# Six edge steps a batch in place of seven in a four-layer graph network, with four hand-overs of all engines replaced by single waits

**Trace summary.** The page is one execution under the profiler, slowest core; times in us unless marked ns, Lnnn a source line. Parts: engine busy times, 40 slices in busy tenths (PEclk is TensorE's granted clock), DMA queues, the critical chain, the costliest instruction groups (busy, mean ns, idle before and its releaser), DMA issues. The chain is left out here.

```text
span 1410.1 us, 21982 instructions
## 1 busy us (share of the span) xinstructions
PE 1159.3 (82%) x4881; PEld 571.2 (41%) x4936; DVE 1073.1 (76%) x2078; ACT 889.6 (63%) x1340; POOL 719.6 (51%) x796
## 2 busy tenths in 40 slices
PE   3456466999999999999999659999676888788876
PEld 2355353333333333333333336544362333333333
DVE  5799776788888888888887566333463999999997
ACT  2344366777777777777775347533385777777774
POOL 3467665788788888878887332076422011111110
PEclk9777778999999999999999879999798999999999
DMA  8311113554544445455552000000002343433342
GB/s 229 90 48 41 48 42 96 175 179 166 179 167 174 171 172 174 167 178 164 176 170 106 1 0 1 0 0 0 0 0 57 94 117 113 121 104 119 113 119 80
DMA packets 102642, 146.30 MB, mean 104 GB/s; under 512 B 18404, under 2 KB 57512, under 8 KB 102568
## 3 DMA queue, kind: packets, MB, share of 16 engines
q1 hardware_dynamic: 99592, 140.92, 31.2%
q10 hardware_dynamic: 2976, 4.59, 1.2%
HBM read 107.29 MB, written 38.17 MB: 103 GB/s over the span
## 5 line engine op out<-in xcount | busy, mean ns | idle before, releaser
L1552 PE MATMUL PS<-WORK,WT 128*128 128x512 f32 x448 | 220.9, 616 | 0.2 <-DVE WORK L964 0.2
L964 DVE SCALAR_TENSOR_TENSOR WORK<-PS,COLB,WORK 128x1024 f32<-128x1024 f32 x112 | 143.8, 1284 | 82.6 <-PE PS L1552 81.7
L1278 ACT ACTIVATE WORK<-PS,COLB 128x1024 f32<-128x1024 f32 x112 | 124.8, 1115 | 128.7 <-PE PS L1577 128.7
L1734 PE MATMUL PS<-WORK 128*128 128x512 bf16 x553 | 141.1, 387 | 60.7 <-ACT PS L1401 55.4
L699 POOL TENSOR_TENSOR WORK<-WORK 128x512 f32<-128x512 f32 x112 | 142.3, 1271 | 88.1 <-DVE WORK L964 88.1
L1137 DVE SCALAR_TENSOR_TENSOR WORK<-PS,WORK 128x1024 f32<-128x1024 f32 x112 | 136.9, 1222 | 27.6 <-PE PS L1734 16.8
L1238 ACT ACTIVATE WORK<-X,STAT 128x128 f32<-128x128 f32 (+1 forms) x256 | 105.6, 486 | 76.7 <-DVE STAT L893 75.8
L969 DVE TENSOR_TENSOR WORK<-PS,WORK 128x1024 f32<-128x1024 f32 x112 | 137.2, 1225 | 13.5 <-PE PS L1563 2.0
L1563 PE MATMUL PS<-WORK 128*128 128x512 bf16 x544 | 137.0, 382 | 2.2 <-POOL WORK L685 0.6
L651 POOL TENSOR_TENSOR STAT<-STAT,COLB 128x4 f32<-128x4 f32 (+1 forms) x64 | 64.8, 1012 | 143.9 <-DVE STAT L883 143.9
L1406 ACT COPY WORK<-PS 128x1024 f32<-128x1024 f32 x112 | 113.1, 1010 | 33.5 <-PE PS L1753 32.9
(11 more groups left out here) (222 smaller groups left out, 2265.6 us busy)
## 6 DMA issues: line engine op xcount, KB each, us to landing
WORK<-neighbour_squares SPq DMA_DIRECT2D x112, 512.0 KB, 3.8
one_hots<-WORK SPq DMA_DIRECT2D x112, 256.0 KB, 2.8
WORK<-one_hots SPq DMA_DIRECT2D x112, 256.0 KB, 2.6
WORK<-adj_dram SPq DMA_DIRECT2D x32, 256.0 KB, 3.1
WORK<-neighbour_parts SPq DMA_DIRECT2D x448, 3.0 KB
out_dram<-X SPq DMA_DIRECT2D x16, 256.0 KB, 2.9
late_maps<-WORK SPq DMA_DIRECT2D x16, 192.0 KB
WORK<-late_maps SPq DMA_DIRECT2D x32, 64.0 KB, 1.9
```

Of the source, the lines that this page charges most:

```text
L964: nc.vector.scalar_tensor_tensor(M[w], bank(3, 2), b2c, GS, ALU.add, ALU.mult).then_inc(s_l1["prod"], 1)
L1278: nc.scalar.activation(SP[w], bank(1, 2).rearrange("p (g e) -> p g e", g=2), ACT.Exp, bias=b1c)\
L1552: last = mm(bank(3 + g), WT[:, W2, :], SP[w][:, g, :], start=True, stop=True)
L1734: last = mm(bank(2 * u + g), g4(QPARTS[v][:, w], (q // 3) * 2 + g), OHB[u][:, g * GC:(g + 1) * GC], start=False, stop=True, skip_group_che ...
```

**Starting point.**

- median of three runs: 1412.58 us (1409.35 to 1414.33)
- profiled execution's own time: 1411.92 us
- span of its profile: 1410.1 us
- busy: TensorE matmul / weight load: 1159.3 us (82%) / 571.2 us (41%)
- busy: VectorE / ScalarE / GpSimd: 1073.1 us (76%) / 889.6 us (63%) / 719.6 us (51%)
- DMA moved: 146.30 MB, mean 104 GB/s

**Reference program.**

```python
def _L1_gnn_ref(r, e, A, W1, b1, W2, b2, Wa, Wd1, bd1, Wd2, bd2):
    diff = e[:, :, :, None] - offsets
    g = jnp.exp(coeff * diff * diff)
    h = ssp(jnp.einsum('bijg,fg->bijf', g, W1) + b1)
    Wf = jnp.einsum('bijf,gf->bijg', h, W2) + b2
    rf = jnp.einsum('bjd,fd->bjf', r, Wa)
    Am = A[:, :, :, None]
    Wf = Wf * Am
    y = jnp.einsum('bjf,bijf->bif', rf, Wf * Am)
    y = ssp(jnp.einsum('bif,df->bid', y, Wd1) + bd1)
    return jnp.einsum('bid,ed->bie', y, Wd2) + bd2
...
def _L3_gnn_ref(x, adj, W, b):
    W1, W2 = (W[:d], W[d:])
    p = jnp.einsum('bnd,do->bno', x, W1 - W2)
    q = jnp.einsum('bnd,do->bno', x, W2)
    pre = p[:, :, None, :] + q[:, None, :, :] + b
    h = jax.nn.relu(pre) * adj[..., None]
    return jnp.max(h, axis=2)
...
h = jnp.maximum(_layernorm(x, axis=-1), 0.0)
x = x + _L0_gnn_ref(h, adj, L0_gnn_W, L0_gnn_b)
h = jnp.maximum(_layernorm(x, axis=-1), 0.0)
x = x + _L1_gnn_ref(h, adj, adj, ...)
h = jnp.maximum(_layernorm(x, axis=-1), 0.0)
x = x + _L2_gnn_ref(h, adj, ...)
h = jnp.maximum(_layernorm(x, axis=-1), 0.0)
x = x + _L3_gnn_ref(h, adj, L3_gnn_W, L3_gnn_b)
```

**Modification.** A node now has 10 plain slots and 64 virtual nodes a graph; the rest of a node's neighbours (up to 22 in all) go, four at a time, to up to three virtual nodes. A plain step takes two slots of all four graphs, five such steps and one for the virtual nodes make a batch: six steps. The lists search 24 largest values of every node in place of 16 and no longer sort the virtual nodes; they make three one-hot maps a batch in place of one, 64 columns a graph in place of 32. In the first edge stage one product with the sum of the maps brings the virtual nodes back, in the second three products, one for each map, with a maximum after each.

Four waits of all engines for all (first layer to the next, then the three between the first edge stage's output, messages, gates and the way into the second edge stage) become waits for single counts, and the first steps of a following stage are issued between the last ones of the stage before. The first loads, parts and transposes of the second edge stage are issued ahead of its own wait. 

```diff
 GB = 4
 G = B // GB
 GC = GB * D
-NS = 12
-NS3 = 20
-NL = NS3 - NS
-KEEP = 16
-ROWS = 24
-VG = N // GB
-STEPS = 7
+NS = 10
+CHUNKS = 3
+NL = 4
+NS3 = NS + CHUNKS * NL
+KEEP = 24
...
+                    total = VT[c % 3][:, VR:2 * VR]
+                    chunk = [PC[c % 2][:, k * VR:(k + 1) * VR] for k in range(CHUNKS)]
+                    pool.wait_ge(s_ls["ptl"], c + 1)
+                    pool.wait_ge(s_vm[c % 3], c // 3 * 80)
+                    nc.gpsimd.tensor_tensor(total, chunk[0], chunk[1], ALU.add).then_inc(s_ls["psum"], 1)
+                    pool.wait_ge(s_ls["psum"], 2 * c + 1)
+                    nc.gpsimd.tensor_tensor(total, total, chunk[2], ALU.add).then_inc(s_ls["psum"], 1)
...
-                    two = slots(M[w], q, 0, 2)
-                    nc.gpsimd.tensor_tensor(two, two, slots(M[w], q, 2, 4), ALU.add).then_inc(s_l1["half"], 1)
-                    pool.wait_ge(s_l1["half"], j + 1)
-                    pool.wait_ge(s_l1["fold"], due(j))
-                    total = SUM.rearrange("p (g i) -> p g i", g=2)
-                    if q % 3 == 0 and q < 6:
-                        nc.gpsimd.tensor_tensor(total, one(M[w], q), other(M[w], q), ALU.add).then_inc(s_l1["fold"], 1)
-                    elif q < 6:
-                        first = one(M[w], q)
-                        nc.gpsimd.tensor_tensor(first, first, other(M[w], q), ALU.add).then_inc(s_l1["quarter"], 1)
-                        pool.wait_ge(s_l1["quarter"], T * 5 + q - q // 3)
-                        out = (total if q % 3 == 1 else
-                               Y[:, bass.ds(T * GC + (q // 3) * 256, 256)].rearrange("p (g i) -> p g i", g=2))
+                    total = by4(SUM)
+                    if q < STEPS - 1:
+                        first, second = (plain(M[w])[:, :, h, :] for h in range(2))
+                    if q == 0:
+                        pool.wait_ge(s_l1["fold"], due(j))
+                        nc.gpsimd.tensor_tensor(total, first, second, ALU.add).then_inc(s_l1["fold"], 1)
+                    elif q < STEPS - 1:
+                        nc.gpsimd.tensor_tensor(first, first, second, ALU.add).then_inc(s_l1["half"], 1)
+                        pool.wait_ge(s_l1["half"], T * 5 + q)
+                        pool.wait_ge(s_l1["fold"], due(j))
+                        out = total if q < STEPS - 2 else by4(Y[:, gsl(T)])
                         nc.gpsimd.tensor_tensor(out, total, first, ALU.add).then_inc(s_l1["fold"], 1)
                     else:
-                        v2, v4 = (virtual(M[w])[:, :, lo:lo + 2, :] for lo in (0, 2))
-                        nc.gpsimd.tensor_tensor(v2, v2, v4, ALU.add).then_inc(s_l1["quarter"], 1)
-                        pool.wait_ge(s_l1["quarter"], T * 5 + 5)
+                        first, second = (virtual(M[w])[:, :, h * 2:h * 2 + 2, :] for h in range(2))
+                        nc.gpsimd.tensor_tensor(first, first, second, ALU.add).then_inc(s_l1["half"], 1)
+                        pool.wait_ge(s_l1["half"], T * 5 + 5)
                         pool.wait_ge(s_l1["vt"], due(T))
-                        nc.gpsimd.tensor_tensor(VS.rearrange("p (q r) -> p q r", q=GB), one(M[w], q), other(M[w], q), ALU.add)\
-                          .then_inc(s_l1["fold"], 1)
+                        pool.wait_ge(s_l1["fold"], due(j))
+                        nc.gpsimd.tensor_tensor(VS.rearrange("p (q r) -> p q r", q=GB), virtual(M[w])[:, :, 0, :],
+                                                virtual(M[w])[:, :, 1, :], ALU.add).then_inc(s_l1["fold"], 1)
...
+                    for r in range(3):
+                        for q in range(GB):
+                            left = REST[r - 1][q] if r else g4(adj, q)
+                            nc.vector.max(top[:, q, r * 8:(r + 1) * 8], left).then_inc(s_ls["max"], 1)
+                        if r < 2:
+                            dve.wait_ge(s_ls["max"], 12 * b + 4 * r + 4)
+                            for q in range(GB):
+                                left = REST[r - 1][q] if r else g4(adj, q)
+                                nc.vector.match_replace(REST[r][q], top[:, q, r * 8:(r + 1) * 8], left, 0.0)\
+                                  .then_inc(s_ls["rep"], 1)
+                            dve.wait_ge(s_ls["rep"], 8 * b + 4 * r + 4)
+                    dve.wait_ge(s_ls["max"], 12 * b + 12)
...
+                    nc.vector.tensor_tensor(PC[u].rearrange("p (b r) -> p b r", b=LATE),
+                                            IOTAC[:, :].rearrange("p (a r) -> p a r", a=1).to_broadcast([128, LATE, VG]),
+                                            rl.rearrange("p (b a) -> p b a", a=1).to_broadcast([128, LATE, VG]),
                                             ALU.is_equal).then_inc(s_ls["ptl"], 1)
-                if active(d, G):
-                    u = d % 2
-                    dve.wait_ge(s_ls["tv"], d + 1)
-                    dve.wait_ge(s_ls["tr"], due(d - 1))
-                    dve.wait_ge(s_ls["lkept"], due(d - 1))
-                    for r in range(3):
-                        left = TV[u] if r == 0 else RESTV[r - 1]
-                        if r:
-                            dve.wait_ge(s_ls["lrep"], 2 * d + r)
-                        nc.vector.max(LT[u][:, r * 8:(r + 1) * 8], left).then_inc(s_ls["lmax"], 1)
-                        if r < 2:
-                            dve.wait_ge(s_ls["lmax"], 3 * d + r + 1)
-                            nc.vector.match_replace(RESTV[r], LT[u][:, r * 8:(r + 1) * 8], left, 0.0)\
-                              .then_inc(s_ls["lrep"], 1)
...
-            with_lists(layer0, 3, lists, EARLY, FIRST1)
-            dve.drain().then_inc(s_phase, 1)
-            dve.wait_ge(s_phase, 10)
-
+            with_lists(layer0, 0, lists, EARLY, FIRST1)
 
             def norm1(t, u):
                 if active(t, G):
                     ln_stats(1, t, u)
                 if active(t - 1, G):
                     ln_shift(1, t - 1)
-            with_lists(norm1, 1, lists, FIRST1, LAST, EXTRA)
+            norm1(0, 0)
+            layer0(G, 0)
+            norm1(1, 1)
+            layer0(G + 1, 1)
+            layer0(G + 2, 0)
+            lists(FIRST1)
+            with_lists(norm1, 1, lists, FIRST1, LAST, EXTRA, 2)
...
-                        if q < 6 and q % 3:
+                        if 0 < q < STEPS - 1:
                             nc.vector.tensor_tensor(M[0], M[0], M[1], ALU.max).then_inc(s_l3["run"], 1)
-                        if q % 3 == 2:
-                            dve.wait_ge(s_l3["run"], T * 4 + (q - q // 3))
-                            two = slots(M[0], q, 0, 2)
-                            nc.vector.tensor_tensor(two, two, slots(M[0], q, 2, 4), ALU.max).then_inc(s_l3["half"], 1)
-                            dve.wait_ge(s_l3["half"], T * 4 + (q // 3 + 1))
-                            dve.wait_ge(s_l3["max"], due(T - 1))
-                            nc.vector.tensor_tensor(YT[v][:, (q // 3) * 256:(q // 3 + 1) * 256]
-                                                    .rearrange("p (g i) -> p g i", g=2), one(M[0], q), other(M[0], q),
+                        if q == STEPS - 2:
+                            dve.wait_ge(s_l3["run"], T * 4 + 4)
+                            dve.wait_ge(s_l3["max"], due((T - 1) * 3))
+                            nc.vector.tensor_tensor(by4(YT[v]), plain(M[0])[:, :, 0, :], plain(M[0])[:, :, 1, :],
                                                     ALU.max).then_inc(s_l3["fold"], 1)
-                        if q == 6:
-                            two = slots(M[1], q, 0, 2)
-                            nc.vector.tensor_tensor(two, two, slots(M[1], q, 2, 4), ALU.max).then_inc(s_l3["half"], 1)
-                            dve.wait_ge(s_l3["half"], T * 4 + 3)
-                            v2, v4 = (virtual(M[1])[:, :, lo:lo + 2, :] for lo in (0, 2))
-                            nc.vector.tensor_tensor(v2, v2, v4, ALU.max).then_inc(s_l3["half"], 1)
-                            dve.wait_ge(s_l3["half"], T * 4 + 4)
+                        if q == STEPS - 1:
+                            first, second = (virtual(M[1])[:, :, h * 2:h * 2 + 2, :] for h in range(2))
+                            nc.vector.tensor_tensor(first, first, second, ALU.max).then_inc(s_l3["half"], 1)
+                            dve.wait_ge(s_l3["half"], T + 1)
                             dve.wait_ge(s_l3["vt"], due(T))
-                            nc.vector.tensor_tensor(VS.rearrange("p (q r) -> p q r", q=GB), one(M[1], q), other(M[1], q),
-                                                    ALU.max).then_inc(s_l3["fold"], 1)
+                            nc.vector.tensor_tensor(VS.rearrange("p (q r) -> p q r", q=GB), virtual(M[1])[:, :, 0, :],
+                                                    virtual(M[1])[:, :, 1, :], ALU.max).then_inc(s_l3["fold"], 1)
...
-                    if q == 5 and active(T - 1, G):
-                        dve.wait_ge(s_l3["un"], T)
```

(170 more changed lines are left out.)

458 lines of the change are left out of this document (205 added, 253 removed).

**Predicted.** The first edge stage, with TensorE busy, was taken to bound the kernel. The terms summed as 1412 - 80 (first edge stage) - 28 (second) + 32 (lists) - 27 (hand-overs) = 1309 us, range 1278 to 1345 us.

**After the run.** The edit saved 5.2% of the run time.

The changed kernel takes 1337.3 us, median of four runs (1336.96 to 1339.71), beside 1410.96 us (1408.78 to 1414.33) for the kernel before on the same chip: a ratio of 0.948, 95% interval 0.9455 to 0.9504. The gain is 74 us; 103 us were forecast.

What follows compares the result with a forecast made beforehand.

Steps and rivals of the forecast that it cites:

- 80 us gained in the first edge stage: First edge stage: one step of seven dropped in 16 batches, 83 us, less about 3 us for wider untangling and second transpose.
- 28 us in the second: Second edge stage, bound by VectorE: 1.9 us net less a batch, 30 us in sixteen, counted as 28 us.
- 27 us at the hand-overs: Hand-overs between stages: 8 us saved into the second edge stage and 5 us at each of four others.
- 32 us lost in the lists: Lists: 1.6 us more a batch for searches and a wider compare; with other engines' work and longer tail, plus 32 us.
- five terms: Hand-overs: 8 us saved into the second edge stage, 5 us at each of the four others, summed as minus 27 us.
- The main cause of the gain: First edge stage bounds the kernel, TensorE busy 554.80 of 579 us; one step fewer in each batch gives minus 80 us.
- The step's price: First edge stage: 112 steps in 579 us, 5.17 us each, with a step's columns left unchanged.
- The step that failed: Second edge stage: VectorE bound, 227.51 of 241 us; its net loss of 1.9 us a batch becomes 28 us gained.
- The way to slower: Plain steps' 256-column products pay full weight loads, 103 us, and lists cost twice the count: about 1440 us; slower, chance 0.04.

**Why the forecast had the direction right and promised too much.**

The forecast was 1309 us: 80 us gained in the first edge stage, 28 us in the second, 27 us at the hand-overs, and 32 us lost in the lists. The kernel went from 1411 us to 1337.3 us, inside the range given (1278 to 1345 us), but 28 us above the likeliest time. Of these 28 us some 17 us are the second edge stage, 8 us the price of a step of the first, and the rest the hand-overs, whose five terms add up to 28 us and not to the 27 us of the sum.

**The main cause of the gain holds.** The first edge stage became 71.9 us shorter (545.7 to 473.8 us between its first product and the first of its output) because it has 96 steps in place of 112, and TensorE alone sets the step. In the changed kernel TensorE is busy for 455.84 us of 456 us inside the stage, at a granted clock of 0.99. When 0.22 us of products were added to every step there, 21 us in all, the stage became 21.4 us longer and the kernel 20.2 us slower, from 1337.3 to 1357.53 us. A step costs nearly the same in both kernels, 4.70 us and 4.74 us, so sixteen fewer are 75 us, less 4 us for the 0.04 us more on each of the 96 left.

**The step's price was mis-sized.** The forecast divided a window of 579 us by 112 steps and had 5.17 us. But the window opened at 205 us, and the first step starts at 236.8 us: some 32 us of the window were the tail of the lists and the lead-in. Another 21 us at its end came after the last step, which starts at 758.1 us. From first start to last start, the 111 intervals before give 4.70 us each. That made 80 us of what was 72 us.

**The lists were right in their sum.** They were put at 32 us more, with 5 us back for the hand-over behind them; the first step of the first edge stage begins 26.6 us later, and VectorE's busy time up to there grew by 25.6 us. With the four hand-overs put back that step began another 4.5 us later, so the lists alone cost about 31 us. By the rows up to that step, the searches and their value loads on VectorE grew by 10.4 us (75.9 to 86.3 us) where 13.4 us had been counted, and the compares that make the one-hot maps by 10.3 us (6.0 to 16.3 us) where 11.2 us had been; the rest of the 25.6 us lies mostly in short operations of the normalisations, which had not been counted. That VectorE's time alone sets this part is not shown: TensorE's products and GpSimd grew by 36.9 and 40.3 us there.

**The hand-overs were mis-sized, all but one.** The early head of the second edge stage was put at 8 us: from the start of the last projection to the first gather it takes 3.8 us in place of 12.1 us. No run put this one back alone. The four others were put at 5 us each. With all four put back, and the stages no longer laid into one another, the kernel took 1348.55 us, 11.2 us more, and its trace has 4.5, 3.7, 0.0 and 3.4 us for them. Between messages and gates nothing is gained (66.8 us for the messages before, after, and with the hand-over put back): so a hand-over does not have one price. That it costs what the next stage's head could have done meanwhile fits these numbers, and is not shown.

**The step that failed is the second edge stage.** It was counted as bound by VectorE, so that what VectorE loses the stage gains, while TensorE "comes close to the new period but does not pass it", so that its added products were put at 2 us in all. VectorE's work did fall, by 2.4 us a batch, even more than forecast. But the batch went only from 19.91 to 19.09 us, and the stage gave 11.2 us and not 28 us. After the change no engine fills it: of 19.09 us VectorE works 16.4 us (188.60 us of 220 us) and TensorE 16.7 us (192.89 us of 220 us), up from 16.1 us. VectorE idles 2.7 us a batch, up from 1.1 us, 2.0 us of it in front of the three maxima, for the products that bring the virtual nodes back.

What takes the gain away is mostly those added products. With the second and third left out and the maxima kept, the batch took 18.08 us and the kernel 1322.23 us; the stage, from its first gather to the end, took 301.3 us, which is 30 us under the kernel before, about what had been forecast with the products in it. With their maxima left out as well, the batch took 17.59 us and the kernel 1312.1 us. So two products that fit into TensorE's total still cost 1.01 us a batch. VectorE's work stayed at 16.3 us without them and its idle time fell by 0.9 us, 0.8 us of it in front of the maxima: what they cost shows as waiting in the middle of VectorE's chain. The 1.2 us a batch that are left in front of the maxima (14.2 us of 220 us) are for the first product, which before the change had a step's time ahead of its maximum. How much of it is TensorE's own 2.3 us on them and how much the order, in which TensorE waits for VectorE and ScalarE in turn, no run parts. The forecast asked whether TensorE's total fits under the period; it had to ask what each product waits for and who waits for it.

None of the other orders that were tried gave all of it back. With ScalarE's copy for these products made first, the kernel took 1333.36 us and the stage was 7.4 us shorter; with the maps' loads issued a step later it took 1336.12 us; with both 1334.6 us. With the maxima taken a step later the wait in front of them was 0.0, and the kernel was slower, 1345.01 us, its stage 5.5 us longer: VectorE then stood idle for 30.3 us of 220 us in front of the multiplies, nearly all for the gathers, and TensorE waited 17.1 us for the transfer of the neighbours' parts. TensorE's granted clock fell to 0.97 in that stretch, against 1.00 in the changed kernel, which by an estimate is up to 0.6 us of a batch of 19.34 us: so the clock may be all of why this order was slower, but without that a batch would still take some 18.8 us. Which order of the three engines and the transfers would serve best was not found, and stays open.

**The way to slower did not come about.** It was feared that twelve 256-column products in place of six of 512 pay their weight load in full, while the lists cost 64 us. The lists cost about 31 us, and the products take the same time. From the timelines of the second edge stage, a plain step's twelve in the changed kernel:

```profile
1101.24 1.47 PE L1736 MATMUL PS<-WORK 128*128 128x256 bf16 x12
```

and a plain step's six in the kernel before (in brackets the idle time ahead of them):

```profile
1150.05 1.47 PE L1734 MATMUL PS<-WORK 128*128 128x512 bf16 x6 [1.19 <-ACT PS L1401]
```

The Trainium skill says on the page "TensorE: Matmul & The Clock Gate", section "Architectural detail: the array is 16× 32×32, not 1× 128×128", that TensorE's queue can pull weight loads ahead of products in flight. The trace agrees: twelve loads of 98 ns (median, in the row below) are 1.18 us, and none of it shows beside 1.47 us of products.

```profile
L1736 PEld LDWEIGHTS PS<-WORK x1152: 95/98/152, 1015.0 to 1315.4; 128*128 128x128 bf16 x192
```

**What to carry to other kernels.**

Take the price of a step from the first and the last start of one instruction, not from a window divided by a count: a window with 32 us ahead of the first step and 21 us behind the last made a step of 4.70 us into one of 5.17 us. Where one engine fills a stage, its work counts in full (21 us added made the stage 21.4 us longer, and sixteen steps fewer made it 71.9 us shorter). Where it fills 94% and another 81%, as in the second edge stage before, taking 2.4 us a batch from the first gave 0.82 us, for two products added to the second engine in the middle of the first one's chain cost 1.01 us a batch though its total fits. A wait that stands in front of one instruction is not yet a cause: here it could be moved away entirely, and as much idle time stood elsewhere. And a run in which an engine comes to wait elsewhere is read together with its clock, which fell to 0.97 in that one.

**What the runs showed of the hardware.**

- The record of a pair of products is longer than what the pair costs in a full queue: the pair for the squared distances shows 0.40 us, and a second pair behind it adds 0.22 us.
- Full waits of all engines cost little here: four of them, with the overlap of the stages that they forbid, are 11.2 us, and the one between messages and gates shows nothing (66.8 us with it and without).
- TensorE's granted clock was higher where the wait had gone: 0.62 over 18 us around the first gather of the second edge stage before, where TensorE had idled for up to 4.48 us at a time, and 0.91 over 20 us there after, where the longest idle time is 1.61 us.
- It also fell inside the second edge stage when the maxima were taken a step later: TensorE idled for 1.30 us, the clock then went to 0.50, and twelve products took 2.40 us in place of 1.47 us.
